# Rebuilding the passage between attention and experts, and moving expert weight copies to ScalarE, in a two-layer kernel

### What is the reference?

```python
xn = _layernorm(x)
# layer 0: splat attention (64 Gaussians) beside a block of softmax attention and top-1 experts
gauss = splat_amplitudes * jnp.exp(-0.5 * d2 / (scales * scales))
attn = jnp.einsum('bis,bjs->bij', gauss, gauss)            # row-normalised, times x @ Wv, then @ Wo
h = xn + _msa(_layernorm(xn, ln1_w, ln1_b), w_qkv, w_proj)  # 16 heads of 8
ffn = h + _moe_mlp(_layernorm(h, ln2_w, ln2_b), gate_w, gate_b, w1, w2)   # argmax of 8 experts, gelu
x = x + splat + ffn
# layer 1: windowed three-way attention, and top-1 experts on the same input
xn = _layernorm(x)
x = x + _L1_attn_ref(xn, ...) + _L1_ffn_ref(xn, ...)
```

### What does the change do?

Four parts. (1) The outputs are turned by a plain product with 36 chosen columns of the identity, in place of a transposition of 128, so that three tiles fill one PSUM bank and DVE divides a bank at a time (seven batches for 16 tiles). The work beside the last attention steps starts two steps earlier and holds 12 of the 16 tiles, the first slot counts and one more transposition. (2) Behind the last step the splat's transpositions and sums are put between the second element's, and its residuals beside its statistics. (3) ACT copies the weights of tiles 1 to 23. (4) Adding results and taking statistics go into separate tile steps, one step earlier; POOL's norm step comes one tile earlier, and DVE's first norms move into the last tile steps.

```diff
-M0_BY_ACT = 16
+M0_BY_ACT = 1
 FIRST_RUN_TILES = 15
-RESULTS_AT = 19
+RESULTS_AT = 18
...
+Y_BATCH = ((0, 3, 4), (3, 6, 5), (6, 8, 6), (8, 10, 5), (10, 12, 6), (12, 14, 0), (14, 16, 1))
+YT_BANK, PROJ_BANK, MSA_BANK, GATE_BANK, COUNT_BANK = (4, 5, 5, 6), (6, 4, 2, 3), (5, 6, 0, 1), (4, 2), (4, 5)
+GAUSS_BANK, SUM_BANK = 7, (6, 7)
+FIRST_BATCH = (HALVES - 1) * MT - 4
...
-                if n == MTILES - 3:
+                if n == MTILES - 4:
...
+        take_yT(2)
+        take_y(GROUPS * QH - 1)
+        take_yT(3)
+        take_gauss(0)
+
+        act.activation(warm[:], eps[:], ACT.Sqrt)
+        take_msaT(2)
+        take_gauss(1)
+        take_msaT(3)
         second_half_norm(tmp_tok, moe_tok)
...
-        def turn_y(lo, hi):
-
+        def turn_y(i):
+
+            lo, hi, bank = Y_BATCH[i]
+            if i < 3:
+                pe.wait_ge(sem("y_taken"), NG * QH)
+                pe.wait_ge(sem("ring_taken"), turn_place(HALVES - 1) + (1 if i == 2 else 0))
+            elif i < 5:
+                pe.wait_ge(sem("y_taken"), GROUPS * QH - 1)
+                pe.wait_ge(sem("msaT_ready"), QH)
+            else:
+                pe.wait_ge(sem("y_taken"), GROUPS * QH)
+                pe.wait_ge(sem("scores_taken"), GROUPS * STEPS * 2)
             for t in range(lo, hi):
-                if t == 2:
-                    pe.wait_ge(sem("gate_sums_ready"), 2)
-                if t == 0:
-                    pe.wait_ge(sem("y_taken"), NG * QH)
-                back = 3 if t < MT else 4
-                if t % MT >= back:
-                    pe.wait_ge(sem("quotients"), t - back + 1)
                 for g in range(NG):
-                    m = pe.transpose(ps[:, y_bank(t), g * P:(g + 1) * P], Yraw[g][:, t * P:(t + 1) * P], ident[:])
-                m.then_inc(sem("y_tok_in_psum"), 1)
+                    at = ((t - lo) * NG + g) * HG * (DK + 1)
+                    m = pe.matmul(ps[:, bank, at:at + HG * (DK + 1)].rearrange("p (h r) -> p h r", r=DK + 1),
+                                  Yraw[g][:, t * P:(t + 1) * P],
+                                  ident[:].rearrange("p (h r) -> p h r", r=32)[:, :, 0:DK + 1], start=True, stop=True)
+            m.then_inc(sem("y_tok_in_psum"), 1)
 
         def turn_quotients(c):
 
-            pe.wait_ge(sem("quotients"), max(4 * c + 4, MT if c else 6))
+            pe.wait_ge(sem("quotients"), y_batches(4 * c + 4))
...
+            if tag == "m0" and lo:
+                pe.wait_ge(sem("yT_ready"), QH + 1)
...
+            elif k == 2:
                 sum_gate()
-                turn_y(0, 2)
-            elif k == 1:
-                turn_y(2, 5)
-            elif k == 2:
-                turn_y(5, MT)
+                turn_y(2)
...
+            elif k == 10:
+                turn_y(3)
+                turn_y(4)
+            elif k == 11:
+                route_counts("m0", COUNT_BANK[0], 0, MT)
+                turn_quotients(2)
...
-                first_batch(n - (HALVES - 1) * MT + 2)
-
-
-        pe.wait_ge(sem("y_taken"), GROUPS * QH)
-        pe.wait_ge(sem("scores_taken"), GROUPS * STEPS * 2)
-        turn_y(MT, NT)
-        route_counts("m0", COUNT_BANK[0], 0, MT)
-        for c in range(QH, NCH):
-            turn_quotients(c)
-        for c in range(QH, NCH):
-            project_y(c)
+                first_batch(n - FIRST_BATCH)
+
+
+        def turn_gauss(c):
+
+            if c == 0:
+                pe.wait_ge(sem("y_taken"), GROUPS * QH)
+                pe.wait_ge(sem("gaussT_ready"), NCH)
+            else:
+                pe.wait_ge(sem("gauss_ready"), c)
+            for t in range(8 * c, 8 * c + 8):
+                m = pe.transpose(ps[:, GAUSS_BANK, (t % 8) * S:(t % 8 + 1) * S], gaussT[:, t * P:(t + 1) * P],
+                                 ident[0:S, 0:S])
+            m.then_inc(sem("gauss_in_psum"), 1)
+
+        def splat_sums(lo, hi):
+
+            for n in range(lo, hi):
+                b, t = divmod(n, MT)
+                if t == 0:
+                    pe.wait_ge(sem("gauss_ready"), b + 1 if b == 0 else 2)
+                    if b == 0:
+                        pe.wait_ge(sem("yT_ready"), NCH)
+                m = pe.matmul(ps[:, SUM_BANK[b], 0:S], xn_tok[:, n, :], gauss[:, n, :], start=t == 0, stop=t == MT - 1)
+                if t == MT - 1:
+                    m.then_inc(sem("splat_products"), 1)
+
+        turn_y(5)
+        turn_y(6)
+        project_y(2)
+        turn_quotients(3)
+        turn_gauss(0)
+        project_y(3)
         turn_msa(2)
+        turn_gauss(1)
         turn_msa(3)
         gate(2)
         gate(3)
-
-        pe.wait_ge(sem("slots_ready"), 1)
-        for t in range(NT):
-            if t % 4 == 0:
-                pe.wait_ge(sem("gaussT_ready"), t // 4 + 1)
-            m = pe.transpose(ps[:, 4 + t // 8, (t % 8) * S:(t % 8 + 1) * S], gaussT[:, t * P:(t + 1) * P],
-                             ident[0:S, 0:S])
-            if t % 8 == 7:
-                m.then_inc(sem("gauss_in_psum"), 1)
+        splat_sums(0, 4)
         route_counts("m0", COUNT_BANK[1], MT, MT)
-
-
-        for b in range(B):
-            pe.wait_ge(sem("gauss_ready"), b + 1)
-            for t in range(MT):
-                n = b * MT + t
-                m = pe.matmul(ps[:, b, 0:S], xn_tok[:, n, :], gauss[:, n, :], start=t == 0, stop=t == MT - 1)
-            m.then_inc(sem("splat_products"), 1)
+        splat_sums(4, NT)
...
-        def quotients_of(b):
-
-            for t in range(b * MT, (b + 1) * MT):
-                dve.wait_ge(sem("y_tok_in_psum"), t + 1)
-                v = ps[:, y_bank(t), :].rearrange("p (h r) -> p h r", r=32)
-                chain(dve.reciprocal(rden[:, t % 2], v[:, :, DK:DK + 1]), st)
-                dve.tensor_tensor(tmp_tok[:, t, :].rearrange("p (h d) -> p h d", d=DK), v[:, :, 0:DK],
-                                  rden[:, t % 2].broadcast_to([P, H, DK]), ALU.mult).then_inc(sem("quotients"), 1)
-
-        def residuals(b):
-
-            for c in range(b * QH, (b + 1) * QH):
-                dve.wait_ge(sem("proj_in_psum"), c + 1)
-                last = dve.tensor_tensor(moe_tok[:, 4 * c:4 * c + 4, :],
-                                         ps[:, PROJ_BANK[c], :].rearrange("p (t d) -> p t d", d=D),
-                                         xn_tok[:, 4 * c:4 * c + 4, :], ALU.add)
-                last.then_inc(sem("msa_done"), 1)
-            dve.wait_ge(sem("msa_done"), (b + 1) * QH)
+        def quotients_of(i):
+
+            lo, hi, bank = Y_BATCH[i]
+            n = hi - lo
+            dve.wait_ge(sem("y_tok_in_psum"), i + 1)
+            v = ps[:, bank, 0:n * H * (DK + 1)].rearrange("p (t h r) -> p t h r", h=H, r=DK + 1)
+            den = rden[:, i % 2, 0:n]
+            chain(dve.reciprocal(den, v[:, :, :, DK:DK + 1]), st)
+            dve.tensor_tensor(tmp_tok[:, lo:hi, :].rearrange("p t (h d) -> p t h d", d=DK), v[:, :, :, 0:DK],
+                              den.broadcast_to([P, n, H, DK]), ALU.mult).then_inc(sem("quotients"), 1)
+
...
+        def residual(c):
+
+            dve.wait_ge(sem("proj_in_psum"), c + 1)
+            dve.tensor_tensor(moe_tok[:, 4 * c:4 * c + 4, :],
+                              ps[:, PROJ_BANK[c], :].rearrange("p (t d) -> p t d", d=D),
+                              xn_tok[:, 4 * c:4 * c + 4, :], ALU.add).then_inc(sem("msa_done"), 1)
+            dve.wait_ge(sem("msa_done"), c + 1)
...
         quotients_of(0)
+        max_rows(HALVES - 1)
+        quotients_of(1)
+        quotients_of(2)
+        gate_row()
         turned("yT_in_psum", YT_BANK, "yT_ready")
-        residuals(0)
-        ln_stats(moe_tok, lo=0, hi=MT, done="h2_var")
+        ln_stats(moe_tok, chunk=residual, lo=0, hi=MT, done="h2_var")
         turned("msaT_in_psum", MSA_BANK, "msaT_ready")
         dve.wait_ge(sem("h2_scale"), 1)
-        gate_logits(0)
         for t in range(MT):
             last = dve.tensor_scalar(tmp_tok[:, t, :], moe_tok[:, t, :], col[:, 0, t:t + 1], col[:, 3, t:t + 1],
                                      ALU.add, ALU.mult)
             if t % 4 == 3:
                 last.then_inc(sem("h2_ready"), 1)
-        quotients_of(1)
+        gate_logits(0)
+        quotients_of(3)
+        quotients_of(4)
         route_slots("m0", COUNT_BANK[0], MT)
-        residuals(1)
-        ln_stats(moe_tok, lo=MT, hi=NT)
+        quotients_of(5)
+        quotients_of(6)
+        ln_stats(moe_tok, chunk=residual, lo=MT, hi=NT)
...
-            elif RESULTS_AT <= i < RESULTS_AT + QH:
-                add_results(i - RESULTS_AT)
-                if i == RESULTS_AT + QH - 1:
+            elif RESULTS_AT <= i < RESULTS_AT + 2 * QH:
+                c, by = divmod(i - RESULTS_AT, 2)
+                if by == 0:
+                    add_results(c)
+                else:
+                    results_stats(c)
+                if i == RESULTS_AT + 2 * QH - 1:
                     stats1(0)
-
```

(82 more changed lines are left out.)

### What does the profiler show before the change?

How to read it: one execution, slowest core, us unless ns; L and a number is a source line. 1 busy time by engine, 2 the same in 40 slices (tenths; PEclk the granted TensorE clock), 3 DMA queues, 4 the chain that set the end, 5 groups by cost and what they waited for, 6 DMA issues and landing times.

```text
span 988.7 us, 21855 instructions
## 1 busy us (share of the span) xinstructions
PE 899.5 (91%) x7985; PEld 451.9 (46%) x7985; DVE 809.3 (82%) x1733; ACT 616.8 (62%) x936; POOL 454.8 (46%) x722
## 2 busy tenths in 40 slices
PE   4879999999999999987987899999999999997983
PEld 2312222222222223477974455555555555553973
DVE  6588999999999997474735888899899998996576
ACT  7656777777777777631355566565666656564941
POOL 3033000100001002343541499997878778786594
PEclk9578999999999999976998999999999999998997
DMA  3334821020212000152227111100000000001113
GB/s 89 100 90 115 144 80 53 23 73 6 70 33 75 2 2 3 38 162 55 65 77 221 34 36 35 36 29 27 25 26 27 24 27 24 27 19 34 39 41 104
DMA packets 71148, 54.12 MB, mean 55 GB/s; under 512 B 8931, under 2 KB 65235, under 8 KB 71043
## 3 DMA queue, kind: packets, MB, share of 16 engines
q1 hardware_dynamic: 67971, 47.25, 17.7%
q0 software_dynamic: 3072, 5.48, 1.8%
HBM read 38.73 MB, written 13.69 MB: 53 GB/s over the span
## 4 chain that ended last, share of the span: by engine, by line
PE 67%; DVE 11%; POOL 10%; issue 6%; ACT 3%; DMA 1%; POOLq 1%; SPq 1%; DVEq 0%; ACTq 0%
PE ps L1320 13%; PE ps L1303 11%; PE ps L1685 9%; PE ps L1270 8%; PE ps L1648 8%; PE ps L1661 3%; PE ps L1636 3%; DVE mx_halves L1846 2%; PE ps L1669 2%; PE ps L1522 2%; PE ps L1532 2%; POOL arena L830 1%; DVE z_and_den L2218 1%; POOL arena L812 1%; DVE key_max L2181 1%
## 5 line engine op out<-in xcount | busy, mean ns | idle before, releaser
L1846 DVE TENSOR_REDUCE mx_halves<-ps 128x1 f32<-128x512 f32 x512 | 328.6, 686 | 24.1 <-PE ps L1270 20.7
L1027 ACT ACTIVATE arena<-ps 128x1024 f32<-128x1024 f32 x256 | 248.1, 1021 | 96.0 <-PE ps L1303 96.0
L2181 DVE TENSOR_REDUCE key_max<-ps 128x64 f32<-128x1024 f32 x128 | 156.5, 1224 | 26.1 <-PE ps L1648 18.6
L1320 PE MATMUL ps<-arena 128*32 128x512 f32 x1024 | 137.2, 608 | 0.0
L1153 ACT ACTIVATE arena<-ps 128x1024 f32<-128x1024 f32 x128 | 131.1, 1024 | 9.7 <-PE ps L1669 7.8
L1303 PE MATMUL ps<-arena 123*128 123x512 bf16 x512 | 135.3, 387 | 0.1
L1648 PE MATMUL ps<-arena 64*128 64x256 f32 x1024 | 132.0, 377 | 1.1 <-POOL arena L812 1.0
L1162 ACT ACTIVATE xnT_and_red<-ps 128x256 f32<-128x256 f32 x128 | 49.2, 384 | 130.5 <-DVE xnT_and_red L2210 130.5
L731 POOL CAST max_parts<-neg_max 128x16 bf16<-128x16 f32 x16 | 3.1, 193 | 268.5 <-DVE neg_max L1835 268.5
L1270 PE MATMUL ps<-arena 48*128 48x512 bf16 x512 | 103.0, 403 | 12.8 <-DVE mx_halves L1846 10.8
L1648 PEld LDWEIGHTS ps<-arena 64*128 64x128 f32 x1024 | 97.7, 187 | 10.2 <-ACT arena L1145 2.4
(11 more groups left out here) (322 smaller groups left out, 1323.9 us busy)
## 6 DMA issues: line engine op xcount, KB each, us to landing
arena<-v_padded SPq DMA_DIRECT2D x128, 64.0 KB
arena<-in_L_ffn_w SPq DMA_DIRECT2D x2, 2048.0 KB, 9.0
arena<-in_L_ffn_w SPq DMA_DIRECT2D x16, 256.0 KB, 6.7
m_tokens_sorted<-xnT_and_red SPq DMA_DIRECT2D x2, 1548.0 KB, 16.2
arena<-m_tokens_sorted SPq DMA_DIRECT2D x48, 64.5 KB, 1.9
arena<-q_parts SPq DMA_DIRECT2D x32, 96.0 KB
arena<-q_parts SPq DMA_DIRECT2D x80, 32.0 KB
arena<-k_parts SPq DMA_DIRECT2D x24, 96.0 KB
```

Of the source, the lines that this page charges most:

```text
L1027: act.activation(probs[:, k % 2, 2 * pair:2 * pair + 2, :], ps[:, 2 * pair:2 * pair + 2, :], ACT.Exp, scale=SCALE) \
L1320: mm = pe.matmul(ps[32 * h:32 * h + 32, YB, :], Vg[:, G % RING, m, h, :], probs[:, n % 2, h, :], start=m == 0, stop=m == MT - 1)
L1846: dve.tensor_reduce(mxh[:, X % 2, i % 2, i // 2:i // 2 + 1], ps[:, ring_bank(r), :], AX, ALU.max, negate=True).then_inc(sem("ring_taken"), 1)
L2181: dve.tensor_reduce(cmax[:, n % 2].rearrange("p (g s) -> p g s", s=TB), ps[:, t:t + 2, :].rearrange("p a (g s j) -> p (a g) s j", s=TB, j= ...
```

### How long did it take before?

| | before |
|---|---|
| median of 3 runs (lowest to highest) | 990.76 us (987.2 to 991.19) |
| profiled execution, its own time | 990.46 us |
| its span | 988.7 us |
| PE busy | 899.5 us (91%) |
| DVE busy | 809.3 us (82%) |
| ACT busy | 616.8 us (62%) |
| share of the chain that ended last | PE 67%, DVE 11%, POOL 10%, issue 6%, ACT 3% |
| granted TensorE clock, 418 to 446 us, 446 to 460 us | 0.75, 0.50 |

### What happened to the run time?

The edit hardly moved the run time (+0.35%).

The changed kernel took 990.64 us (median of 20 runs, 988.08 to 995.98), the kernel before 987.38 us (20 runs, 984.87 to 991.19): a ratio of 1.0035, with a 95% interval of 1.0022 to 1.0047. It is slower by some 3 us.

What follows compares the result with a forecast made beforehand. It took TensorE to bound the last attention steps, then a chain through VectorE, ScalarE and TensorE, with VectorE and GpSimd at the experts' end; 8 - 6 + 1 - 3, about zero, with a slight lean to gain, gave 988.5 us, range 982 to 996.

Steps and rivals of the forecast that it cites:

- Attention's end 8 us later: Last attention steps: turning eight tiles goes from 3.9 to 8 us, four more add 4, counts and one transposition about 1.
- price of 0.125 us for an instruction: Turning products beside attention: a plain float32 product is two instructions, short ones like the gate's taking 0.125 us each.
- 6 us back in the passage: Between attention's end and the experts: turning and dividing half done ahead, splat sums not waiting, slots 4 us earlier; 6 us gained.
- The clock, on which I leaned: Slight lean to gain, without a size: a passage with fewer gaps may keep the clock up.
- ScalarE's copies, up to 1 us lost: Expert tiles: those with weights copied by ScalarE follow at 2.02 us, the fifteen before at 2.00; up to 1 us lost.
- 3 us back at the tiles' end: Twentieth hidden product to layer 1's value products: 16.5 us passed, about 13 needed; 3 us gained.
- 8 - 6 + 1 - 3: Whole change: attention's end 8 us later, 6 back behind it, 1 lost to copies, 3 back at tiles' end; about zero.

### Why was the prediction wrong?

**Main cause.** The changed kernel is 3.3 us slower (990.64 against 987.38 us) because it turns the attention outputs by plain float32 products instead of transpositions. A product is two instructions where a transposition is one, each about 0.12 us, and TensorE is the engine that sets the time on both sides of attention's end. With the products alone put into the kernel before, it took 993.2 against 988.45 us, 0.42% slower. With all 16 tiles turned by transpositions and nearly all else as changed, the kernel took 984.62 us against 988.38 for the kernel before, 0.36% faster. The rest of the change is thus worth 3.8 us, and the products take away 3.3 + 3.8 = 7.1. Set against a second set of runs of the changed kernel, taken together with it, the kernel with transpositions was 11.3 us faster (984.62 against 995.96 us); why the changed kernel took 5 us more in that set than in the first is not shown. From the first changed step to layer 1's windows the traces show 159.2 us with transpositions and 165.8 with products, both with the granted clock at 1.00 until 430 us: 6.6 us that no fall of the clock made. Falls come on top, with 1.4 us in the one trace of the changed kernel that has one.

**Attention's end 8 us later: right.** From the value products 13 steps before the end to the last ones the traces show 33.5 us before and 41.3 after, +7.8. Eight tiles took 7.40 us instead of 3.84, four more 3.69, counts and a transposition 0.8. The price of 0.125 us for an instruction had been read from the gate's products; here it was 0.117. The Trainium skill's page "TensorE: Matmul & The Clock Gate" calls transposition mode four times faster for float32 (section Terms); for these 128 x 128 blocks the traces show 0.122 us against twice 0.117, a factor of 1.9, so the trace does not agree, and the measurement decides.

**6 us back in the passage: too much, and the step that failed.** The stretch from attention's end to the first expert tile fell from 41.4 to 37.5 us, by 3.9, and by 5.3 in a second trace of the same kernel. I had laid the passage out as hand-overs between engines, in which TensorE's work would hide. In the trace it is the chain: 12.1 us from 422.05 to 434.13 us without a wait, 3.76 of them the products of the last four tiles. With transpositions for 12 of the 16 tiles the stretch took 34.3 us. The two traces of the changed kernel differ by the clock: with 0.50 granted from 426 to 428 us the stretch took 37.5 us, with 1.00 past 430 us 36.1. So 0.7 us of the 2.1 that were missing is there at the full clock too, and 1.4 go with its fall.

**The clock, on which I leaned: the wrong way round.** I forecast a slight gain because a passage with fewer gaps might keep the clock up, and gave a fall no price. TensorE's records show no gap, and the clock fell to about 0.50 within or right behind bursts of these products (16 or 32 products, 32 or 64 instructions) in four of the five traces that have such bursts: within the last two attention steps in two, behind attention in two others. In the kernel before it stood at 1.00 until 432 us, 14 us behind attention's end, and only then fell. The fall does not happen in every execution. With VectorE copying the weights of tiles 0 to 15 again, in an execution of 994.24 us, the clock fell in both places and the stretches around attention's end took 44.4 and 39.1 us; in an execution of the changed kernel of 989.97 us it fell in neither, and they took 41.3 and 36.1. That is 6.1 us between two executions of nearly the same code there. It fits the changed kernel's scatter (from 988.08 to 995.98 us in one set of runs, and five of six above 993.9 us in another), but no trace of the unaltered changed kernel shows the longer kind, so that this explains all its long runs is inferred.

**ScalarE's copies, up to 1 us lost: nearly right.** From the first hidden product to the twentieth 39.5 us passed instead of 38.0; with VectorE's copies back they took 38.5, so 1.0 us of the 1.5 is the copies'.

**3 us back at the tiles' end: right, and partly given back.** From the twentieth hidden product to layer 1's value products 13.6 us passed instead of 16.5. But the second half of the results then came from memory later than VectorE wanted them (2.2 us of waiting, 2.3 in the second trace), which the forecast left out. The next stretch grew from 35.3 to 36.1 us in one trace, to 35.5 in the other.

So the sum was 7.8 - 3.9 + 1.5 - 3.0 + 0.8 = +3.2 us, where I had 8 - 6 + 1 - 3 and a lean to gain. In the second trace, with the clock up, it was 165.8 - 164.7 = +1.1. That 990.64 us came out near the 988.5 us that I forecast is partly luck: I started from 990.76 us for the kernel before, the median of three runs, and 20 runs gave 987.38. As a change, I forecast a gain of 2.3 us, and 3.3 were lost.

**The move ahead was not the loss.** With the turning of four tiles, the first counts and one transposition put back behind attention the kernel took 996.1 us, so no less than the changed kernel in either set of runs: attention's end came 3.7 us earlier and the passage took 8.9 us longer. 3.3 to 4.5 us of that were expected from the work alone; beside the rest stands a clock of 0.50 from the last quarter of 32 products in a row onwards.

### What carries over to other kernels?

Before a transposition is replaced by a product to pack PSUM better or to spare another engine some instructions, count TensorE's instructions, above all where the chain of waits names TensorE. Work that fills gaps of one engine must be checked against the chain of the stretch it is put into, and not against the engines' busy shares. When a change has good parts and one dear part, undo the parts one by one in the changed kernel: here that turned 0.35% slower into 0.36% faster. Where a kernel's times scatter by several microseconds, see which kind of execution the trace is of before reading a sum from it: two traces of the changed kernel gave +3.2 and +1.1 us for the same stretches.

### What did the runs show of the hardware?

A TensorE without gaps was no warrant for its clock. With its records at 2.00 us busy in each 2 us window, the granted clock fell from 1.00 to 0.50 within or right behind bursts of 32 or 64 instructions (16 or 32 float32 products of 36 columns), in four of five traces, and the score products beside it went from 0.86 to 1.71 us. With transpositions in the same place it stayed at 1.00 until about 430 us, and with products of 128 columns in the kernel before until 436, each in one trace. What it is in those bursts that lets the clock fall was not tried.

A float32 product of a 128 x 128 block took two instructions, which followed each other every 0.12 us with 36 and with 128 columns alike (0.117 and 0.119); a transposition of the same block took one, of 0.122 us.
